# Two expert layers around an attention: how the first layer's result is gathered and summed, and where the second layer's fill stands

## The chip, the cores and the metric

One core of a Trainium2 chip runs the whole program as one launch. The metric is device time in microseconds: the median of three runs of the kernel. A separate, profiled execution gives the trace from which the rows below come; its span runs from the first to the last instruction. TensorE is PE, its weight loads PEld, VectorE is DVE, ScalarE is ACT, GpSimd is POOL, and SyncE is SP. All data is fp32 unless said otherwise.

## The reference

There are 2048 tokens of 128 numbers (8 batches of 256). Three residual steps follow each other:

```
x = x + 0.5 * ffn(layernorm(x))      # layer one
x = x + attention(layernorm(x))
x = x + 0.5 * ffn(layernorm(x))      # layer two, the same weights

ffn(u):   e = floor(u @ wr + br) mod 8            # one of 8 experts for each token
          y = relu(u @ W1[e] + b1[e]) @ W2[e] + b2[e]      # 128 -> 512 -> 128
attention(u):  q = elu(u Wq + bq) + 1;  k = elu(u Wk + bk) + 1;  v = u Wv + bv
               kv = k^T v for each of 16 heads of 8;  a = q kv
               out = (sigmoid(u Wg + bg) * a) Wo + bo
```

## The kernel before, in words

**Tiles.** The tokens are 16 tiles (TT) of 128 rows, token on partition; a batch is two tiles. For an expert layer the rows are sorted by expert into 23 tiles (NT): one of each of the 8 experts (E), and up to 15 extra tiles (NX) for experts with more than 128 rows. A tile of the sorted order has one expert. The weights of the 8 experts lie in `blocks` in SBUF; each extra tile's expert block (578 KB) is copied by a DMA from `blocks` into one of 13 places of a ring, at an index that SP reads from `te` (`weights`, L230).

**Layer one.** DVE computes row statistics and the routing (`route_experts` L785, `route_first` L810), ACT writes the normalized rows (`rows_normal`, L436), and SP writes these to the DRAM tensor `y` in four groups (L251 to 253), waiting for ACT between; the loads of the second weights w2 (L254) stand behind these writes on SP's queue. POOL then gathers the rows of each sorted tile from `y` with 23 indirect DMAs (`gather_rows`, L345), after waiting for the list of sources and for the four writes (L390, L391). PE turns a tile, multiplies by W1 (L581) and W2 (L592); ACT and DVE take turns with bias and relu; DVE scales the result by 0.5 and adds b2 (L1007). SP writes each result tile to the DRAM tensor `sorted0` (L268); between these writes it issues the block copies of the extra tiles, the first four ahead of the loop (EARLY, L262), the rest after the stores of which `t % 3` is not 2 (L269). The attention's weights and biases are loaded by SP ahead of the loop (`attention_loads`, L221).

**Back to token order.** POOL waits for the last ten stores (L394) and then gathers one tile of tokens at a time from `sorted0` with an indirect DMA that adds to its destination, x in SBUF (`add_y`, L353). Sixteen of these, x1 = x + 0.5 y, stand in a hand-written order (L397 to L425) with `root`, the power -0.5 of the variance of a group of rows (L338; groups NORM1 of 2, 2, 2, 2, 4 and 4 tiles), and with `add_bias`, which makes x1 + bo (`x1bo`) for a group (L361).

**Attention.** Ten turns (TURNS) run as a software pipeline over the 8 batches (L1062 for DVE, L679 for PE, L498 for ACT): turn i projects batch i, multiplies keys and values of batch i - 1, and makes the output projection and x2 of batch i - 2. `project_out` (L666) multiplies the gated rows by Wo; DVE adds `x1bo` to the product out of PSUM (L1097). Between, DVE takes steps of a generator `side`: the norm of the rows of later batches (`input_levels` L972, which waits for a group's gathers, then `inverse_root_levels` L744), one level at a call of `next`. In turns 0, 1, 2 and 4 a group's norm is run to its end before the turn closes (SIDE, L1060). PE warms up with three products of 512 columns when the first group is there (`run_warm`, L676).

**Routing of layer two.** It is done in two parts (PARTS, L39): the first HT tiles, whose routing is put beside the last turns as `side` from turn HALF_TURN on (`first_half_routing`, L914, 21 levels), and the rest after the last turn (`route_second`, L873). HT is 8 and HALF_TURN 6. POOL scatters the rows to `sorted1`, one indirect DMA for each of 16 tiles (`dispatch`, L368): the first part after its positions (`routed`) are there, the second after those of the second part. Places with no row must hold a mark, so SP has filled all of `sorted1` from `empty_row` before (L273 to L275), 2990 KB in one DMA; it is issued behind all of layer one's stores on SP's queue, once the gathers of tiles 4 and 5 have landed.

**Layer two** reads the sorted tiles in order (SP, L244), computes as layer one, adds x2 and scatters to the output (POOL, L384).

Of the kernel before, what the change touches and what calls it, by code (L numbers as in the profile page):

```python
# [22 lines left out]
I32, U32 = mybir.dt.int32, mybir.dt.uint32  # L23
ALU = mybir.AluOpType
# [10 lines left out]
NT = E + NX  # L35
HT = TT // 2

# [20 lines left out]
AHEAD = 2  # L58
EARLY = 4


def build(nc, x_d, wq_d, bq_d, wk_d, bk_d, wv_d, bv_d, wg_d, bg_d, wo_d, bo_d,
          wr_d, br_d, w1_d, b1_d, w2_d, b2_d, out_d, sorted_d, y_d):
    ctx = ExitStack()
    with ctx:
# [10 lines left out]
        x1bo = sb("x1bo", [P, TT, D])  # L76
        rows = sb("rows", [P, TT, WIDE])
# [10 lines left out]
        wo, bgh = sb("wo", [P, D]), sb("bgh", [P, 1])  # L88
        bias_rows, bias_hi, bias_mid = sb("bias_rows", [P, 4, D]), sb("bias_hi", [P, 3, D], BF16), sb("bias_mid", [P, 3, D], BF16)
        bias_sel, bias_parts = sb("bias_sel", [P, 3, D]), sb("bias_parts", [P, 3, D], BF16)  # L90
        wrb, brb, wrsum = sb("wrb", [P, D]), sb("brb", [P, 1]), sb("wrsum", [P, 1])
# [81 lines left out]
        x1_in = [sem(f"x1_in{i}") for i in range(len(NORM1))]  # L173
        route_in, b1_in, b2_in, w_in, wa_in = sem("route_in"), sem("b1_in"), sem("b2_in"), [[sem(f"w{i}_in{k}") for k in range(n)] for i, n in ((1, E // 2), (2, E))], sem("wa_in")
# [12 lines left out]
        stored = [[sem(f"f{f}_stored{u}") for u in range(YB)] for f in range(2)]  # L187
        x1bo_ready = sem("x1bo_ready")
        n2_ready, nt_done, nt_copied = sem("n2_ready"), sem("nt_done"), sem("nt_copied")
# [24 lines left out]
        def _(sp):  # L214
# [31 lines left out]
            for e in range(0, E, 2):  # L246
# [17 lines left out]
            attention_loads()  # L264
            late = iter(range(EARLY, NX))
            for t in range(NT):
# [7 lines left out]
            sp.dma_start(sorted_d[1].rearrange("(p k) w -> p k w", p=P),  # L274
                         empty_row[:].rearrange("p (a w) -> p a w", a=1).to_broadcast([P, NT, WIDE])).then_inc(filled, 16)  # L275

# [20 lines left out]
        def _(pool):  # L297
# [54 lines left out]

            def add_y(j):  # L353
# [7 lines left out]
            def add_bias(g):  # L361

                t, m = NORM1[g]
                pool.wait_ge(x1_in[g], 16 * m)
                G.tensor_tensor(x1bo[:, t:t + m, :], xres[:, t:t + m, :],
                                bias_rows[:, 3:4, :].to_broadcast([P, m, D]), ALU.add).then_inc(x1bo_ready, 1)

# [26 lines left out]
            for t in range(NT - YB, NT):  # L394
                pool.wait_ge(stored[0][t % YB], moved(t, YB))
            pool.wait_ge(wa_ready, 1)
            for j in range(5):  # L397
                add_y(j)
            root(FIRST1)
            add_y(5)  # L400
            root(FIRST1 + 1)
            add_y(6)
            add_y(7)
            root(FIRST1 + 2)
            add_y(8)
            add_bias(0)
            add_y(9)
            root(FIRST1 + 3)
            add_y(10)
            add_y(11)  # L410
            add_bias(1)
            add_y(12)
            root(FIRST1 + 4)
            add_y(13)
            add_y(14)
            add_bias(2)
            add_y(15)
            add_bias(3)
            root(FIRST1 + 5)
            add_bias(4)  # L420
            add_bias(5)
            root(FIRST2)
# [10 lines left out]
        def _(act):  # L433
            A = nc.scalar

            def rows_normal(f, b):  # L436
# [61 lines left out]
            for i in range(TURNS):  # L498
# [23 lines left out]
                if i == HALF_TURN + 2:  # L522
                    for b in range(1, B // 2):
                        rows_normal(1, b)
            for b in range(B // 2, B):
                act.wait_ge(rstd_ready, FIRST2 + 2)
                rows_normal(1, b)
# [4 lines left out]
        def _(pe):  # L532
# [142 lines left out]
            pe.wait_ge(x1_in[0], 16 * NORM1[0][1])  # L675
            run_warm(3)  # L676
# [24 lines left out]
        def _(dve):  # L701
# [241 lines left out]
            def attention_weights():  # L943

                dve.wait_ge(wa_in, 16 * 10)
                V.tensor_scalar(wo[:], wo[:], 0.5, None, ALU.mult)
                V.tensor_scalar(bgh[:], bgh[:], 0.5, None, ALU.mult)
                V.memset(minus_one[:], -1.0)
                n = signal(V.tensor_scalar(bias_rows[:, 0:2, :], bias_rows[:, 0:2, :], 1.0, None, ALU.add))
                yield  # L950


                dve.wait_ge(dve_step, n)
                n = signal(V.tensor_copy(bias_hi[:], bias_rows[:, 0:3, :]))
                yield
                dve.wait_ge(dve_step, n)
                n = signal(V.tensor_tensor(bias_rows[:, 0:3, :], bias_rows[:, 0:3, :], bias_hi[:], ALU.subtract))
# [3 lines left out]
                n = signal(V.tensor_copy(bias_mid[:], bias_rows[:, 0:3, :]))  # L961
                yield
                dve.wait_ge(dve_step, n)
                V.tensor_tensor(bias_rows[:, 0:3, :], bias_rows[:, 0:3, :], bias_mid[:], ALU.subtract)
# [3 lines left out]
                V.scalar_tensor_tensor(bias_parts[:], bias_rows[:, 0:3, :], ident32[:, 2:3], bias_sel[:], ALU.mult, ALU.add  # L968
                                       ).then_inc(wa_ready, 1)
                yield  # L970

            def input_levels(g):  # L972

                t, m = NORM1[g]
                dve.wait_ge(x1_in[g], 16 * m)
                tile_stats(1, t, m // 2)
                yield
                n = signal(tile_stats(1, t + m // 2, m // 2))
                yield
                dve.wait_ge(dve_step, n)  # L980
                n = signal(aggregate(1, t, m))
                yield
                dve.wait_ge(dve_step, n)
                add_eps(1, t, m)
                yield
# [76 lines left out]
            for i in range(TURNS):  # L1062
# [53 lines left out]
                if i == TURNS - 2:  # L1116
# [9 lines left out]
                    dve.wait_ge(dve_step, aggregate_of)  # L1126
                    add_eps(2, HT, HT - PER_BATCH)
                    next(side, None)
# [43 lines left out]
```

## Time and profile before

| | us |
|---|---|
| median of 3 runs | 236.11 |
| all three | 235.57, 236.11, 239.92 |
| the profiled execution | 237.44 |
| its span | 235.7 |
| PE busy in the span | 142.0 |
| DVE | 111.2 |
| POOL | 107.7 |
| ACT | 72.7 |

The profiled execution is 237.44 us, its span 235.7: 1.7 us lie around the span. A row of the chain gives start, length, and engine or DMA with the line; a row of a timeline gives start, length, engine, line, operation, what is written from what, a count, and in brackets the idle time ahead of it and what ended it. A row of groups ends with busy time, mean ns of one, and idle time ahead.

### The profile page before, as it was taken

Reading aid. Unit: us, or ns where it says so; the run is one execution under the profiler, and the core shown is the slowest. Engines: PE = TensorE matmul, PEld = TensorE weight load, DVE = VectorE, ACT = ScalarE, POOL = GpSimd, SP = SyncE. Lnnn points to the kernel's source line nnn. Section 1 sums busy time; section 2 is a strip of 40 time slices with the busy share of each in tenths; the row PEclk is TensorE's granted clock in tenths of the full one; section 3 lists DMA queues with packets and bytes.
Section 4 is the critical chain, followed back from the end, with each engine's and each line's share of the span. In section 5 each row is a group of like instructions: output and inputs, shape, how many; then the busy total and the mean of one; then the engine's idle time right before and its main releaser. Section 6 shows DMA issues by size and latency. Waiting matters only on the chain.

```text
span 235.7 us, 3545 instructions
## 1 busy us (share of the span) xinstructions
PE 142.0 (60%) x995; PEld 124.3 (53%) x995; DVE 111.2 (47%) x543; ACT 72.7 (31%) x231; POOL 107.7 (46%) x119
## 2 busy tenths in 40 slices
PE   0011459999998608743886598400006999999920
PEld 0000249999997603432655375200006999999910
DVE  1989504343655202523275768986000546555520
ACT  2055014434342100640443256240002343443400
POOL 8220477773000068871875520277740064645460
PEclk9999999999999975995699979755555899999985
DMA  5956959689875213399111000012827999995000
GB/s 143 307 205 188 285 180 368 137 307 279 313 264 229 87 25 42 101 280 198 22 22 24 0 1 3 1 68 90 314 90 207 331 304 287 304 321 227 14 22 0
DMA packets 29923, 38.85 MB, mean 165 GB/s; under 512 B 3380, under 2 KB 23769, under 8 KB 29904
## 3 DMA queue, kind: packets, MB, share of 16 engines
q1 hardware_dynamic: 25360, 32.88, 42.5%
q0 software_dynamic: 4544, 5.74, 10.7%
q8 instruction: 8, 0.13, 0.2%
q14 instruction: 11, 0.09, 0.1%
HBM read 12.06 MB, written 9.25 MB: 90 GB/s over the span
## 4 chain that ended last, share of the span: by engine, by line
PE 41%; DMA 15%; POOL 15%; DVE 14%; issue 7%; ACT 3%; SPq 1%; POOLq 1%; ACTq 0%; DVEq 0%
PE bank L581 19%; PE bank L592 15%; DMA rows<-sorted,pos 7%; POOL rows L356 7%; POOL sorted L375 5%; PE bank L563 2%; DVE stats L719 2%; DMA xin<-y,source 2%; POOL rs L342 2%; DMA rows<-in_L_attn_x 2%; DVE norm L725 2%; PE bank L552 1%; ACT rows L439 1%; DMA stage<-blocks 1%; DMA sorted<-rows,pos 1%
## 5 line engine op out<-in xcount | busy, mean ns | idle before, releaser
L356 POOL DMA_INDIRECT rows<-sorted,pos x16 | 25.1, 1569 | 31.9 <-DMA sorted<-ybuf 28.3
L384 POOL DMA_INDIRECT out<-ybuf,xin x23 | 22.6, 982 | 31.8 <-DVE ybuf L1013 28.2
L454 ACT ACTIVATE xt<-bank 128x128 f32<-128x128 f32 x46 | 13.0, 286 | 62.0 <-PE bank L563 62.0
L349 POOL DMA_INDIRECT xin<-y,source x23 | 22.4, 973 | 20.4 <-DVE source L934 13.7
L563 PE MATMUL bank<-ident,xin 128*128 128x128 f32 x46 | 13.7, 302 | 26.2 <-DMA xin<-sorted 20.4
L342 POOL TENSOR_TENSOR rs<-var,minus_half 128x2 f32<-128x2 f32 (+4 forms) x10 | 12.2, 1216 | 31.2 <-DVE var L737 31.1
L997 DVE TENSOR_SCALAR hid<-bank,blocks 128x128 f32<-128x128 f32 x32 | 9.0, 344 | 34.0 <-PE bank L581 34.0
L719 DVE BATCH_NORM_STATS2 stats<-rows 128x6 f32<-128x128 f32 x48 | 11.0, 279 | 23.7 <-DMA rows<-sorted,pos 18.5
L563 PEld LDWEIGHTS bank<-ident,xin 128*128 128x128 f32 x46 | 7.1, 154 | 26.8 <-DMA xin<-sorted 21.0
L581 PE MATMUL bank<-xt,blocks 128*128 128x128 f32 x128 | 21.1, 318 | 0.2 <-ACT xt L454 0.2
L581 PE MATMUL bank<-xt,stage 128*128 128x128 f32 x144 | 19.2, 276 | 1.3 <-DMA stage<-blocks 1.0
L581 PEld LDWEIGHTS bank<-xt,blocks 128*128 128x128 f32 x128 | 19.5, 233 | 0.6 <-ACT xt L454 0.5
L439 ACT ACTIVATE rows<-rows,shift,rstd 128x128 f32<-128x128 f32 x32 | 12.6, 480 | 20.3 <-DVE shift L760 20.3
L592 PE MATMUL bank<-stage,hid 128*128 128x128 f32 x144 | 18.7, 275 | 0.0
L581 PEld LDWEIGHTS bank<-xt,stage 128*128 128x128 f32 x144 | 17.5, 192 | 1.6 <-issue 1.6
L482 ACT ACTIVATE norm<-rows,shift,rstd 128x128 f32<-128x128 f32 x16 | 7.0, 490 | 35.9 <-DVE shift L760 35.9
L375 POOL DMA_INDIRECT sorted<-rows,pos x16 | 15.7, 982 | 5.2 <-issue 4.6
L592 PEld LDWEIGHTS bank<-stage,hid 128*128 128x128 f32 x144 | 17.4, 192 | 0.0
L592 PE MATMUL bank<-blocks,hid 128*128 128x128 f32 x128 | 16.9, 275 | 0.0
L592 PEld LDWEIGHTS bank<-blocks,hid 128*128 128x128 f32 x128 | 15.6, 192 | 0.0
L463 ACT ACTIVATE hid<-bank,stage 128x128 f32<-128x128 f32 x40 | 11.4, 368 | 11.4 <-PE bank L581 11.4
L544 PE MATMUL bank<-onehot,ones 128*128 128x64 bf16 (+1 forms) x3 | 0.7, 235 | 23.6 <-DVE onehot L806 23.6
(165 smaller groups left out, 298.9 us busy)
## 6 DMA issues: line engine op xcount, KB each, us to landing
stage<-blocks SPq DMA_DIRECT2D x18, 578.0 KB, 3.8
spare<-blocks SPq DMA_DIRECT2D x12, 578.0 KB, 4.2
sorted<-empty_row SPq DMA_DIRECT2D x1, 2990.0 KB, 14.3
xin<-sorted SPq DMA_DIRECT2D x23, 130.0 KB, 3.3
blocks<-in_L_ffn_W SPq DMA_DIRECT2D x4, 512.0 KB, 8.0
blocks<-in_L_ffn_W SPq DMA_DIRECT2D x8, 256.0 KB, 5.1
sorted<-ybuf SPq DMA_DIRECT2D x23, 64.0 KB, 3.5
rows<-in_L_attn_x SPq DMA_DIRECT2D x4, 256.0 KB, 3.8
```

Of the source, the lines that this page charges most:

```text
L342: G.tensor_tensor(rs0[ln][:, t:t + m], var[ln][:, t:t + m], minus_half[:, t:t + m], ALU.pow).then_inc(pow_ready, 1)
L349: G.indirect_dma_start(xin[:, t % XIN, 0:D], None, y_d, bass.IndirectOffsetOnAxis(ap=source[:, t:t + 1].bitcast(U32), axis=0)).then_inc(xi ...
L356: G.indirect_dma_start(xres[:, j, :], None, sorted_d[0], bass.IndirectOffsetOnAxis(ap=pos[:, j:j + 1].bitcast(U32), axis=0), compute_op=AL ...
L375: G.indirect_dma_start(sorted_d[f], bass.IndirectOffsetOnAxis(ap=pos1[:, j:j + 1].bitcast(U32), axis=0), rows[:, j, :], None).then_inc(dis ...
L384: G.indirect_dma_start(out_d.rearrange("b s d -> (b s) d"), bass.IndirectOffsetOnAxis(ap=xin[:, t % XIN, ID:ID + 1].bitcast(U32), axis=0), ...
L439: ins = A.activation(rows[:, j, 0:D], xres[:, j, :], ACT.Identity, bias=shift[2 * f][:, j:j + 1], scale=rstd[2 * f][:, j:j + 1])
L454: A.activation(xt[:, t % 3], xt_ps[t % 2], ACT.Copy).then_inc(s["xt_copied"], 1)
L463: ins = A.activation(hid[:, t % 3, c, :], h_ps[t % 3][:, c, :], ACT.Relu, bias=w[:, B1 + c:B1 + c + 1])
L563: T(xt_ps[t % 2], xin[:, t % XIN, 0:D], ident32[:]).then_inc(s["xt_done"], 1)
L581: ins = MM(h_ps[t % 3][:, c, :], w[:, W1 + c * P:W1 + (c + 1) * P], xt[:, t % 3], start=True, stop=True)
L592: ins = MM(y_ps[t % 2], hid[:, t % 3, c, :], w[:, W2 + c * D:W2 + (c + 1) * D], start=(c == 0), stop=(c == FC - 1))
L719: ins = V.bn_stats(stats[ln][:, j, :], xres[:, j, :])
```

## The change

- `y` is written by ACT's queue: a group is issued after ACT has issued the rows of the next batch (`rows_to_memory`). SP's four waits and writes are gone, so its w2 loads follow its first loads at once.
- The fill of `sorted1` is issued by SP in the loop of layer one, after the store of tile 14 (FILL_AT), with no wait. The block copies are spread over stores with `t % 4` other than 3.
- `gather_y` is a plain indirect DMA into a new tile `yin`; DVE adds `yin` to x for a group as a first level of `input_levels`, which has one more level for it. `x1bo` and `add_bias` are gone from POOL; the order of its gathers and roots is new.
- The bias bo comes into the output projection by one more product: `bias_parts` holds it twice, and DVE's preparation of the biases runs over 4 rows in place of 3. x2 is the product plus x1.
- HT is 10: the first part has ten tiles, HALF_BATCHES is 5 and HALF_TURN 7.

```
-HT = TT // 2
+HT = 10
+FILL_AT = 14
...
-            + [(2, 0, HT), (2, HT, HT - PER_BATCH), (2, TT - PER_BATCH, PER_BATCH)]
+            + [(2, 0, HT), (2, HT, TT - PER_BATCH - HT), (2, TT - PER_BATCH, PER_BATCH)]
...
-        HALF_BATCHES = B // 2
+        HALF_BATCHES = HT // PER_BATCH
...
-            for g in range(GROUPS):
-                sp.wait_ge(row_ready, (g + 1) * GT // PER_BATCH)
-                sp.dma_start(y_d.rearrange("(t p) d -> p t d", p=P)[:, group(g), :], rows[:, group(g), 0:D]).then_inc(rows_out, 16)
...
             for t in range(NT):
                 sp.wait_ge(L[0]["y_evac"], t + 1)
                 sp.dma_start(sorted_d[0][t * P:(t + 1) * P, :], ybuf[:, t % YB, :]).then_inc(stored[0][t % YB], 16)
-                for x in islice(late, 0 if t % 3 == 2 else 1):
+                for x in islice(late, 0 if t % 4 == 3 else 1):
                     weights(0, x)
-            sp.wait_ge(x1_in[2], 16 * NORM1[2][1])
-            sp.dma_start(sorted_d[1]..., empty_row...).then_inc(filled, 16)
+                if t == FILL_AT:
+                    fill()
...
                 G.indirect_dma_start(
-                    xres[:, j, :], None, sorted_d[0],
-                    bass.IndirectOffsetOnAxis(ap=pos[:, j:j + 1].bitcast(U32), axis=0),
-                    compute_op=ALU.add).then_inc(x1_in[norm1_of(j)], 16)
+                    yin[:, j, :], None, sorted_d[0],
+                    bass.IndirectOffsetOnAxis(ap=pos[:, j:j + 1].bitcast(U32), axis=0)).then_inc(y_in[norm1_of(j)], 16)
...
+            def rows_to_memory(g):
+                act.wait_ge(row_ready, (g + 1) * GT // PER_BATCH)
+                act.dma_start(y_d.rearrange("(t p) d -> p t d", p=P)[:, group(g), :], rows[:, group(g), 0:D]).then_inc(rows_out, 16)
             for b in range(B):
                 rows_normal(0, b)
+                if b % 2 == 0 and b > 0:
+                    rows_to_memory(b // 2 - 1)
+            rows_to_memory(GROUPS - 1)
...
+                MM(o_ps.rearrange("p t n -> p (t n)"), ones16[:, 0:P], bias_out[:], start=True, stop=False)
                 for j in range(PER_BATCH):
-                    ins = MM(o_ps[:, j, :], gat[:, k, j * P:(j + 1) * P], wo[:], start=True, stop=True)
+                    ins = MM(o_ps[:, j, :], gat[:, k, j * P:(j + 1) * P], wo[:], start=False, stop=j == PER_BATCH - 1)
...
-                dve.wait_ge(x1_in[g], 16 * m)
+                dve.wait_ge(y_in[g], 16 * m)
+                V.tensor_tensor(xres[:, t:t + m, :], xres[:, t:t + m, :], yin[:, t:t + m, :], ALU.add
+                                ).then_inc(x1_ready, 1)
+                yield
+                dve.wait_ge(x1_ready, g + 1)
                 tile_stats(1, t, m // 2)
...
-                    dve.wait_ge(x1bo_ready, norm1_of(PER_BATCH * c) + 1)
-                    V.tensor_tensor(xres[:, v, :], o_ps, x1bo[:, v, :], ALU.add).then_inc(x2_ready, 1)
+                    V.tensor_tensor(xres[:, v, :], o_ps, xres[:, v, :], ALU.add).then_inc(x2_ready, 1)
```

The order on POOL, with g for a gather, r for a root and b for a bias sum of a group:

```
before  g0-4 r1 g5 r2 g6 g7 r3 g8 b0 g9 r4 g10 g11 b1 g12 r5 g13 g14 b2 g15 b3 r6 b4 b5
after   g0-4 r1 g5 g6 r2 g7 g8 r3 g9 g10 g11 r4 g12 g13 g14 g15 r5 r6
```

## Rows read from the trace of the kernel before

**Rows 1.** Windows by stage: busy us (instructions) by engine, granted clock, DMA share, GB/s.
```profile
98.00:111.00 13.00, 5.52 (x26) 3.73 (x25) 4.47 (x21) 4.27 (x13) 6.68 (x7) 0.79 1.07 255
134.00:154.00 20.00, 13.21 (x64) 9.91 (x64) 16.21 (x100) 9.92 (x26) 3.26 (x3) 0.81 0.01 2
```

**Rows 2.** The chain that ended last, in order of time.
```profile
26.74 5.15 DMA xin<-y,source
...
40.97 0.89 PE bank L581 x8
...
77.58 1.13 PE bank L581 x8
...
81.74 1.55 DMA sorted<-ybuf
...
84.14 1.59 POOL rows L356
...
98.50 10.77 DMA rows<-sorted,pos
```

**Rows 3.** Timeline of SP's queue.
```profile
16.40 4.97 SPq L253 DMA_DIRECT2D y<-rows  x4
...
32.63 5.22 SPq L235 DMA_DIRECT2D stage<-blocks  x4
...
45.99 0.50 SPq L235 DMA_DIRECT2D stage<-blocks  x1
...
74.33 0.50 SPq L235 DMA_DIRECT2D stage<-blocks  x1
...
97.32 0.59 SPq L274 DMA_DIRECT2D sorted<-empty_row  x1
```

**Rows 4.** The page's list of DMA issues: count, KB each, us to landing.
```profile
sorted<-empty_row SPq DMA_DIRECT2D x1, 2990.0 KB, 14.3
```

**Rows 5.** Groups of POOL's instructions on two tiles: shortest, median, longest ns.
```profile
L356 POOL DMA_INDIRECT rows<-sorted,pos x16: 1530/1566/1606, 84.1 to 124.6; - x16
...
L349 POOL DMA_INDIRECT xin<-y,source x23: 947/952/1447, 26.7 to 54.9; - x23
```

**Rows 6.** Timelines of PE, DVE and POOL in the attention.
```profile
89.36 5.49 PE L538 MATMUL bank<-blocks,ident 128*128 128x512 f32 x6 [7.97 <-DMA rows<-sorted,pos]
...
101.05 0.16 DVE L754 TENSOR_TENSOR varh<-rsq,varh 128x2 f32<-128x2 f32 x1
...
110.72 0.72 POOL L342 TENSOR_TENSOR rs<-var,minus_half 128x2 f32<-128x2 f32 x1 [5.61 <-DVE var L737]
...
120.68 0.48 DVE L719 BATCH_NORM_STATS2 stats<-rows 128x6 f32<-128x128 f32 x2
...
123.98 0.46 DVE L719 BATCH_NORM_STATS2 stats<-rows 128x6 f32<-128x128 f32 x2
...
127.81 0.49 DVE L719 BATCH_NORM_STATS2 stats<-rows 128x6 f32<-128x128 f32 x2 [2.57 <-DMA rows<-sorted,pos]
...
129.07 0.27 PE L627 MATMUL bank<-ones,bias_parts 128*128 128x256 bf16 x1
...
130.98 2.48 POOL L365 TENSOR_TENSOR x1bo<-rows,bias_rows 128x512 f32<-128x512 f32 x2
...
131.02 1.23 DVE L751 TENSOR_TENSOR rsq<-rs 128x4 f32<-128x4 f32 x1 [0.76 <-POOL rs L342]
132.29 1.19 DVE L754 TENSOR_TENSOR varh<-rsq,varh 128x4 f32<-128x4 f32 x1
```

**Rows 7.** Timelines of DVE and POOL at the last x2 sum and the dispatches.
```profile
152.09 0.42 DVE L1097 TENSOR_TENSOR rows<-bank,x1bo 128x256 f32<-128x256 f32 x1
...
152.72 0.17 DVE L861 CAST pos<-posf 128x8 int32<-128x8 f32 x1
...
153.71 1.07 POOL L375 DMA_INDIRECT sorted<-rows,pos  x1 [0.78 <-issue]
...
162.31 0.17 DVE L902 CAST pos<-posf 128x8 int32<-128x8 f32 x1
```

More of the change, by code:

```diff
@@ L75, in build @@
         norm = sb("norm", [P, TT, D])
-        x1bo = sb("x1bo", [P, TT, D])
+        yin = sb("yin", [P, TT, D])
         rows = sb("rows", [P, TT, WIDE])
@@ L88, in build @@
         wo, bgh = sb("wo", [P, D]), sb("bgh", [P, 1])
-        bias_rows, bias_hi, bias_mid = sb("bias_rows", [P, 4, D]), sb("bias_hi", [P, 3, D], BF16), sb("bias_mid", [P, 3, D], BF16)
-        bias_sel, bias_parts = sb("bias_sel", [P, 3, D]), sb("bias_parts", [P, 3, D], BF16)
+        bias_rows, bias_hi, bias_mid = sb("bias_rows", [P, 4, D]), sb("bias_hi", [P, 4, D], BF16), sb("bias_mid", [P, 4, D], BF16)
+        bias_sel, bias_parts = sb("bias_sel", [P, 4, D]), sb("bias_parts", [P, 5, D], BF16)
+        bias_out = bias_parts[:, 3:5, :].rearrange("p a n -> p (a n)")
         wrb, brb, wrsum = sb("wrb", [P, D]), sb("brb", [P, 1]), sb("wrsum", [P, 1])
@@ L167, in build @@
         TURNS = B + 2
-        HALF_BATCHES = B // 2
+        HALF_BATCHES = HT // PER_BATCH
         HALF_TURN = HALF_BATCHES + 2
         x_in = [sem(f"x_in{i}") for i in range(GROUPS)]
-        x1_in = [sem(f"x1_in{i}") for i in range(len(NORM1))]
+        y_in = [sem(f"y_in{i}") for i in range(len(NORM1))]
         route_in, b1_in, b2_in, w_in, wa_in = sem("route_in"), sem("b1_in"), sem("b2_in"), [[sem(f"w{i}_in{k}") for k in range(n)] for i, n in ((1, E // 2), (2, E))], sem("wa_in")
@@ L187, in build @@
         stored = [[sem(f"f{f}_stored{u}") for u in range(YB)] for f in range(2)]
-        x1bo_ready = sem("x1bo_ready")
+        x1_ready = sem("x1_ready")
         n2_ready, nt_done, nt_copied = sem("n2_ready"), sem("nt_done"), sem("nt_copied")
@@ L265, in _, with fill @@
             late = iter(range(EARLY, NX))
+            def fill():
+                sp.dma_start(sorted_d[1].rearrange("(p k) w -> p k w", p=P),
+                             empty_row[:].rearrange("p (a w) -> p a w", a=1).to_broadcast([P, NT, WIDE])).then_inc(filled, 16)
             for t in range(NT):
@@ L351, in gather_rows, with gather_y @@
                     bass.IndirectOffsetOnAxis(ap=source[:, t:t + 1].bitcast(U32), axis=0)).then_inc(xin_ready[0][t % XIN], 16)
-            def add_y(j):
+            def gather_y(j):
                 G.indirect_dma_start(
-                    xres[:, j, :], None, sorted_d[0],
-                    bass.IndirectOffsetOnAxis(ap=pos[:, j:j + 1].bitcast(U32), axis=0),
-                    compute_op=ALU.add).then_inc(x1_in[norm1_of(j)], 16)
[L361 to L366, printed above, removed]
+                    yin[:, j, :], None, sorted_d[0],
+                    bass.IndirectOffsetOnAxis(ap=pos[:, j:j + 1].bitcast(U32), axis=0)).then_inc(y_in[norm1_of(j)], 16)
             def dispatch(p, first=0, last=TT):
@@ L395, in _ @@
                 pool.wait_ge(stored[0][t % YB], moved(t, YB))
-            pool.wait_ge(wa_ready, 1)
             for j in range(5):
-                add_y(j)
+                gather_y(j)
             root(FIRST1)
-            add_y(5)
+            gather_y(5)
+            gather_y(6)
             root(FIRST1 + 1)
-            add_y(6)
-            add_y(7)
+            gather_y(7)
+            gather_y(8)
             root(FIRST1 + 2)
-            add_y(8)
-            add_bias(0)
-            add_y(9)
+            gather_y(9)
+            gather_y(10)
+            gather_y(11)
             root(FIRST1 + 3)
[L409 to L412, printed above, removed]
+            gather_y(12)
+            gather_y(13)
+            gather_y(14)
+            gather_y(15)
             root(FIRST1 + 4)
[L414 to L418, printed above, removed]
             root(FIRST1 + 5)
-            add_bias(4)
-            add_bias(5)
             root(FIRST2)
@@ L522, in _ @@
                 if i == HALF_TURN + 2:
-                    for b in range(1, B // 2):
+                    for b in range(1, HALF_BATCHES):
                         rows_normal(1, b)
-            for b in range(B // 2, B):
+            for b in range(HALF_BATCHES, B):
                 act.wait_ge(rstd_ready, FIRST2 + 2)
@@ L953, in attention_weights @@
                 dve.wait_ge(dve_step, n)
[L954 removed]
+                n = signal(V.tensor_copy(bias_hi[:], bias_rows[:]))
                 yield
                 dve.wait_ge(dve_step, n)
[L957 removed]
+                n = signal(V.tensor_tensor(bias_rows[:], bias_rows[:], bias_hi[:], ALU.subtract))
                 V.tensor_scalar(bias_sel[:], bias_hi[:], ident32[:, 0:1], None, ALU.mult)
@@ L967, in attention_weights @@
                 dve.wait_ge(dve_step, n)
-                V.scalar_tensor_tensor(bias_parts[:], bias_rows[:, 0:3, :], ident32[:, 2:3], bias_sel[:], ALU.mult, ALU.add
+                V.scalar_tensor_tensor(bias_parts[:, 0:4, :], bias_rows[:], ident32[:, 2:3], bias_sel[:], ALU.mult, ALU.add)
+                V.scalar_tensor_tensor(bias_parts[:, 4, :], bias_rows[:, 3, :], ident32[:, 2:3], bias_sel[:, 3, :], ALU.mult, ALU.add
                                        ).then_inc(wa_ready, 1)
@@ L1126, in _ @@
                     dve.wait_ge(dve_step, aggregate_of)
-                    add_eps(2, HT, HT - PER_BATCH)
+                    add_eps(2, HT, TT - PER_BATCH - HT)
                     next(side, None)
```

8 lines of the change are left out of this document (3 added, 5 removed).

## The prediction

> **What bounds the kernel now.** One core, so no die to compare; I went from the windows by stage to the chain of waits, then to the timelines of SP's queue and of the engines around the places where the chain leaves TensorE. The windows [rows 1] show a stretch, 82 to 154 us, in which no engine is full: the x1 gathers and the attention. From 98 to 111 us the DMA engines are full (share 1.07) while PE is busy for 5.5 us of 13. The chain [rows 2] names it: a gather issued at 98.50 takes 10.77 us, beside the 2990 KB fill of the second layer's sorted rows, which SP starts at 97.32 [rows 3] and which lands 14.3 us later [rows 4]. Behind it GpSimd sets the pace: 16 accumulating gathers of 1.57 us each [rows 5] and six bias sums, in order with the roots that each group of rows needs. The layers themselves are bound by PE, two groups of 0.89 us and a transpose, 1.89 us a tile [rows 2].
>
> **The change part by part.** All times are those of the profiled execution (237.44 us, span 235.7); the median of the runs shown, 236.11, is 1.33 less, and the forecast is given on the median.
>
> *Start.* SP no longer waits for the normalized rows before the w2 loads; they go out from about 8 us and not from 21.4, the end of the four y writes [rows 3]. ACT gets four issues, each about the 0.50 us of a block's issue [rows 3]: some 2.2 us behind its activations, so the last y write goes out near 23.6 and lands, by the 1.55 us of the last store [rows 2] or double that, at 25 to 27. The first gather goes out at 26.74 [rows 2], so this costs nothing, at worst 0.5. That gather lands after 5.15 us now, among the w2 loads; the last store, which has the engines to itself, lands in 1.55 [rows 2]. I take 1.7 off the start of layer one (0 to 2).
>
> *SP's queue in layer one.* The first block copy goes out at 32.63 [rows 3], when the last w2 load is in; then the biases, ready at about 27, decide, and with some 1.5 us until SP has read the index it goes at 28.5, 4.1 earlier. From there to the fifth block 13.4 us (45.99), to the fifteenth 28.3 more (74.33), with 15 stores between; the new pattern has two stores fewer ahead of it, about 1.4 us. So the last block goes out at 28.5 + 13.4 + 26.9 = 68.8 instead of 74.33. PE's first product of the last tile stands at 77.58; by 40.97 + 18 x 1.89 it could be at 75.0, and the late blocks are the 2.6 us between [rows 2]. With 1.7 at the start, PE ends 4.3 earlier, the last store would go out at 77.4 and not 81.74.
>
> *The fill.* It follows store 14: issued at 70.0, it lands at 84.3 by its 14.3 us [rows 4]. Eight stores follow it on the same queue. A gather on another queue was held 10.77 us by it, so I let the stores land behind it, with some 1.4 us of their own: 85.7, where the last one lands at 81.74 + 1.55 = 83.3 now and the first gather follows 0.85 later [rows 2]. GpSimd's gathers of y wait for all of them: the start of the gathers moves by **+2.4**, from 84.14 to 86.5. Ends: -3.8 if the stores pass the fill, +4.5 if the 8 stores take 0.45 each on top. By the Trainium skill, DMA: Bandwidth & Descriptors, Queues, rings and completion order, each engine takes one ring's descriptors in order, and turns by packets between rings. By the turns a gather on a ring of its own would keep about half its speed beside the fill, and the 10.77 us speak against that; by the order within a ring the stores wait, and the sum would be the same as here.
>
> *Gathers and sums.* A plain gather stands in the trace at 0.95 us of GpSimd, an accumulating one at 1.57, both with 0.30 after them [rows 5]. GpSimd from the first gather to the root of turn 2: 16 x 1.25 + 0.5 (the longest first one) + five roots of 0.72 (110.72 [rows 6]) to 1.04 with gaps, 4.7 = 25.2 us, then 0.8 of short VectorE steps: 26.0 at least, where DVE begins turn 3 at 120.68 [rows 6], 36.5 after 84.14. At most 33.4: only the stall of 5.6 (110.72 [rows 6]) goes, 2.5 of sums come. By the turns: the first pair of rows is taken to land 1 us sooner (0 to 1.5; no plain gather with the DMA engines idle is in this trace). PE's warm-up of 5.49 us from 89.36 [rows 6] follows that landing and would end at 93.9, where the transposes of batch 0 now wait for their norm until 95.6: some 1.6 us earlier, which puts its q at 10.8 after the first gather. A turn with nothing beside it is 3.3 us (120.68 to 123.98 [rows 6]); turns 0, 1 and 2 carry a group's sum (0.42 for 256 columns by the x2 sum [rows 7], up to 0.84 for 512), statistics, root and short steps, 5.4, 5.1 and 6.5 us. That makes 27.8, near the GpSimd end since the gathers have just run out: **-8.7**.
>
> *Turn 4.* VectorE waits 2.57 us for the last group's gather (127.81), and two short steps take 1.23 and 1.19 us beside the bias sum of 512 columns on GpSimd that is gone, where such a step takes 0.16 beside a gather [rows 6]. These 4.7 us go, a sum of 0.7 comes: **-4.0** (-4.8 to 0). Such a loss is what the Trainium skill gives in SBUF — State Buffer, Who interferes with whom: a two-input VectorE step is shut out by a GpSimd step that reads SBUF; the pair of rows agrees, and the new sums, which have two such inputs, meet only short roots.
>
> *Rest of the attention.* Each output projection gets one more product of 0.27 us (129.07 [rows 6]), eight in all: +2.2 at most, +1.0 taken, since PE is busy 13.2 us of 20 [rows 1]. The idle stretch of turn 4 let the clock fall (0.81 granted over 134 to 154, so in part the lower level of 1.2 GHz [rows 1]); about 1.5 us of half-speed turn go with it. The routing of the first part starts one turn later; a short wait for its ranks and the root of ten columns add about 1.3. Together **+0.8** (-1.5 to +3).
>
> *First part of ten tiles.* Now the last x2 sum starts at 152.09, positions stand at 152.9 and GpSimd dispatches at 153.71 [rows 7]. With the later start some seven of the 21 routing steps remain after that sum: 2.5 us in place of 0.8, **+1.7** (0.5 to 2.5). The 16 dispatches behind run at the same pace; the second routing's positions were there at 162.5 [rows 7], before the ninth dispatch (153.71 + 2.02 + 7 x 1.28 = 164.7), so having ten first hides nothing. The second layer, PE-bound, does not move.
>
> Sum: +2.4 - 8.7 - 4.0 + 0.8 + 1.7 = **-7.8**, 237.44 to 229.6 and **228.3** on the median.
>
> **The rivals.** (1) *The stores are not held by the fill* (their packets mix with it): for it that a store amid block copies lands in a few us; against it the 10.77. Then the start of the gathers moves -3.8 and not +2.4: 222.1. (2) *VectorE is the bound and the gathers were half hidden*: VectorE is busy 16.2 of 20 us from 134 to 154 [rows 1], and its sums are new work; for it that load, against it the 2.57 us that it waited for a gather. The stretch then keeps the upper 33.4 us, turn 4 gains 4.0: +2.4 - 3.1 - 4.0 + 0.8 + 1.7 = -2.2: 233.9. (3) *The fill is late and nothing is hidden, slower*: SP does not gain its 4.1 us, since the loads ahead of it now run beside the input, and the fill goes out at 74. It lands at 88.3, the eight stores and GpSimd's start 4.4 later: 92.7, +8.6. With the small gains of rival 2 (-3.1 - 4.0) and the upper ends of the rest of the attention (+3) and the routing (+2.5) the sum is +7.0: 243.1. It decides once the fill is issued after about 72 us. (4) *The fill still meets the gathers*, moved but not hidden: this needs gathers not waiting for the stores, and they do wait; it is left with rival 3.
>
> **How the numbers follow.** The forecast has 0.57 (own range 225 to 231.5), rival 1 0.22, rival 2 0.15, rival 3 0.04, the rest to either side. A measurement of this kernel tells about 2%, 4.7 us, from no change: below 231.4 is faster. The forecast's upper edge lies there, rival 2 beyond it: faster 0.84, same 0.12, slower 0.04. The range reaches rival 1 and most of rival 2: 220.5 to 233.5.
>
> **What would show it.** Right: the first block copy on SP near 28.5 us and no late blocks at the last tiles; the fill issued near 70 and the last stores landing only with it; gathers of 0.95 us; no VectorE wait of several us on a gather in turns 1 to 4; short steps of 0.16 throughout; PE at full clock through the turns; 2 to 3 us between the last x2 sum and the first dispatch. Wrong: stores landing within 3 us of their issue while the fill runs (rival 1); DVE without gaps and turns of more than 5 us (rival 2); a fill issued after 72 us, or the first gather of y after 90 (rival 3).

## The result, and the profile after

The changed kernel takes **224.50 us** (median of 4 runs, 223.21 to 225.33) against 236.07 for the kernel before on the same chip: ratio 0.9518, 95% interval 0.9465 to 0.9571. The forecast was 228.3, the range 220.5 to 233.5. The profiled execution after is 225.33 us with a span of 223.6, where 237.44 and 235.7 stood: the span is 12.1 shorter, the forecast's sum was 7.8.

Timeline of SP's queue after, with [rows 3] as its counterpart:

```profile
28.59 5.25 SPq L237 DMA_DIRECT2D stage<-blocks  x4
...
67.00 0.50 SPq L237 DMA_DIRECT2D stage<-blocks  x1
...
68.30 1.69 SPq L267 DMA_DIRECT2D sorted<-empty_row  x1
70.03 11.18 SPq L272 DMA_DIRECT2D sorted<-ybuf  x8
```

The chain that ended last, after, around the last store, against [rows 2]:

```profile
28.98 3.69 DMA xin<-y,source
...
80.78 3.84 DMA sorted<-ybuf
85.38 0.95 POOL yin L357
```

The fill lands 15.0 us after its issue, by the page's list of DMA issues after:

```profile
sorted<-empty_row SPq DMA_DIRECT2D x1, 2990.0 KB, 15.0
```

The fill is in at 83.30. The last store, issued at 80.78, lands at 84.62, 1.32 behind the fill, although alone it needs 1.55 [rows 2]. By this the fill sets when the gathers of y begin (85.38, where 84.14 stood); `fill_idle` below tests it.

Timeline of POOL after: the first gather, the roots of turns 2 and 4, and the first dispatch:

```profile
85.38 0.95 POOL L357 DMA_INDIRECT yin<-sorted,pos  x1 [29.17 <-DMA sorted<-ybuf]
...
110.79 1.04 POOL L343 TENSOR_TENSOR rs<-var,minus_half 128x4 f32<-128x4 f32 x1 [0.32 <-DVE var L732]
120.02 1.01 POOL L343 TENSOR_TENSOR rs<-var,minus_half 128x4 f32<-128x4 f32 x1 [8.18 <-DVE var L732]
...
141.51 1.06 POOL L368 DMA_INDIRECT sorted<-rows,pos  x1 [2.86 <-issue]
```

Timeline of DVE before, with [rows 6]: the statistics with which turns 5 and 7 and the last stretch (turns 8 and 9) begin:

```profile
133.95 0.46 DVE L719 BATCH_NORM_STATS2 stats<-rows 128x6 f32<-128x128 f32 x2
...
142.28 0.48 DVE L719 BATCH_NORM_STATS2 stats<-rows 128x6 f32<-128x128 f32 x2
...
146.30 0.46 DVE L719 BATCH_NORM_STATS2 stats<-rows 128x6 f32<-128x128 f32 x2
```

Timeline of DVE after: the statistics with which turns 3, 5 and 7 and the last stretch begin, the sum and the short steps of turn 4, and the last x2 sum [rows 6, 7]:

```profile
112.54 0.48 DVE L714 BATCH_NORM_STATS2 stats<-rows 128x6 f32<-128x128 f32 x2
...
116.95 0.69 DVE L972 TENSOR_TENSOR rows<-rows,yin 128x512 f32<-128x512 f32 x1
...
121.06 0.16 DVE L746 TENSOR_TENSOR rsq<-rs 128x4 f32<-128x4 f32 x1 [1.05 <-POOL rs L343]
121.26 0.16 DVE L749 TENSOR_TENSOR varh<-rsq,varh 128x4 f32<-128x4 f32 x1
...
121.89 0.45 DVE L714 BATCH_NORM_STATS2 stats<-rows 128x6 f32<-128x128 f32 x2
...
128.82 0.45 DVE L714 BATCH_NORM_STATS2 stats<-rows 128x6 f32<-128x128 f32 x2
...
133.02 0.48 DVE L714 BATCH_NORM_STATS2 stats<-rows 128x6 f32<-128x128 f32 x2
...
138.14 0.41 DVE L1096 TENSOR_TENSOR rows<-bank,rows 128x256 f32<-128x256 f32 x1
```

Each step of the span is the distance between two such rows, before and after:

| step | predicted | before | after | measured |
|---|---|---|---|---|
| first gather of y | +2.4 | 84.14 | 85.38 | +1.24 |
| from there to turn 3 | -8.7 | 36.54 | 27.16 | -9.38 |
| turn 4 (statistics to statistics) | -4.0 | 9.97 | 6.06 | -3.91 |
| turn 5 to the last x2 sum | +0.8 | 18.14 | 16.25 | -1.89 |
| last x2 sum to first dispatch | +1.7 | 1.62 | 3.37 | +1.75 |
| dispatches and layer two | 0 | 81.99 | 82.09 | +0.10 |

With turn 3, which kept its length (3.30, then 3.29), they add up to -12.1. Three of the five priced terms stand within 0.7 us; the first and the fourth were mis-sized, by 1.2 and 2.7. The first step is known to about 1 us only: in the traces of six kernels that differ only from there on, the first gather stands between 84.43 and 86.39.

In the fourth, turns 5 and 6 are 1.40 us shorter (8.33 before, 6.93 after), turn 7 is 0.18 longer and the last stretch 0.67 shorter. The windows of the kernel before show TensorE's clock there, by turn from turn 5 (busy us and instructions of PE, PEld, DVE, ACT and POOL, then granted clock, DMA share, GB/s):

```profile
133.80:137.20 3.40, 1.79 (x6) 1.19 (x7) 2.65 (x15) 3.27 (x9) 0.00 (x0) 0.85 0.00 0
137.20:142.30 5.10, 5.02 (x24) 3.91 (x23) 3.40 (x23) 1.97 (x5) 1.65 (x1) 0.77 0.01 2
142.30:146.10 3.80, 3.55 (x22) 2.84 (x22) 3.02 (x18) 2.17 (x6) 0.00 (x0) 1.00 0.02 4
146.10:152.10 6.00, 2.85 (x16) 1.97 (x14) 5.54 (x41) 2.60 (x7) 0.49 (x1) 0.81 0.01 1
```

The same windows after:

```profile
121.70:124.90 3.20, 2.35 (x13) 1.45 (x12) 2.71 (x15) 3.05 (x9) 0.00 (x0) 1.00 0.01 3
124.90:128.70 3.80, 3.72 (x24) 2.88 (x24) 2.65 (x15) 2.19 (x6) 0.00 (x0) 1.00 0.00 0
128.70:133.00 4.30, 3.75 (x24) 2.95 (x24) 3.36 (x22) 1.70 (x4) 1.95 (x1) 1.00 0.02 4
133.00:138.10 5.10, 2.61 (x18) 1.69 (x16) 4.93 (x36) 3.95 (x10) 0.46 (x1) 0.97 0.01 2
```

The window of turn 6 holds 24 products on PE both times: 5.02 us of them at a granted clock of 0.77, 3.72 at 1.00.

### The profile page after: what moved, and what is told of

The parts are those of the page before. It is cut to its first block, busy times and chain, and to the rows that moved or that the text cites. A ratio compares the mean times of both kernels' runs of the same rounds, so it can differ in the third digit from the quotient of the medians.

```text
span 223.6 us, 3554 instructions
## 1 busy us (share of the span) xinstructions
PE 137.3 (61%) x1003; PEld 121.4 (54%) x1003; DVE 112.7 (50%) x550; ACT 72.7 (33%) x231; POOL 92.6 (41%) x113
## 4 chain that ended last, share of the span: by engine, by line
PE 45%; DVE 20%; POOL 13%; DMA 8%; issue 7%; ACT 2%; SPq 2%; POOLq 1%; ACTq 0%; DVEq 0%
PE bank L575 20%; PE bank L586 18%; POOL sorted L368 5%; POOL rs L343 3%; POOL yin L357 3%; PE bank L557 3%; DVE norm L720 2%; DVE stats L714 2%; DMA rows<-in_L_attn_x 2%; DMA sorted<-ybuf 2%; DMA xin<-y,source 2%; DVE mv L727 2%; PE bank L546 1%; DMA sorted<-rows,pos 1%; ACT norm L476 1%
## 5 line engine op out<-in xcount | busy, mean ns | idle before, releaser
L357 POOL DMA_INDIRECT yin<-sorted,pos x16 | 15.7, 979 | 33.3 <-DMA sorted<-ybuf 29.2
L343 POOL TENSOR_TENSOR rs<-var,minus_half 128x2 f32<-128x2 f32 (+3 forms) x10 | 11.6, 1159 | 30.6 <-DVE var L732 30.6
L575 PE MATMUL bank<-xt,blocks 128*128 128x128 f32 x128 | 21.7, 325 | 0.0
L575 PEld LDWEIGHTS bank<-xt,blocks 128*128 128x128 f32 x128 | 20.2, 240 | 0.3 <-ACT xt L448 0.3
L538 PE MATMUL bank<-onehot,ones 128*128 128x128 bf16 (+2 forms) x3 | 0.7, 232 | 26.5 <-DVE onehot L801 26.5
```

Of the source, the lines that this page charges most:

```text
L343: G.tensor_tensor(rs0[ln][:, t:t + m], var[ln][:, t:t + m], minus_half[:, t:t + m], ALU.pow).then_inc(pow_ready, 1)
L357: G.indirect_dma_start(yin[:, j, :], None, sorted_d[0], bass.IndirectOffsetOnAxis(ap=pos[:, j:j + 1].bitcast(U32), axis=0)).then_inc(y_in[ ...
L575: ins = MM(h_ps[t % 3][:, c, :], w[:, W1 + c * P:W1 + (c + 1) * P], xt[:, t % 3], start=True, stop=True)
```

## The experiments

All are edits of the changed kernel, and their ratios are to the kernel before on the same chip; that of the change is 0.9518. The runs are from several chips, so the ratios compare better than the times. Where a run's time doesn't tell it from the change, its trace was read from first gather to first dispatch (56.13 us after).

**Where the fill stands.** Three kernels take it out of the loop of layer one. `fill_after` puts it where it was, behind the first three groups of gathers; `fill_idle` waits for the last group:

```
-                if t == FILL_AT:
-                    fill()
+            sp.wait_ge(y_in[2], 16 * NORM1[2][1])     # fill_idle: y_in[5], NORM1[5]
+            sp.dma_start(sorted_d[1]..., empty_row...).then_inc(filled, 16)
```

> The changed kernel with the fill at its old place, behind the landing of tiles 4 and 5, amid the y gathers. The first gather goes out near 82.2, 3.2 us earlier, but a gather is then held some 8 us longer, as before the change; with plain gathers and full clock lost for a turn I expect 5 to 6 us on top, net 2 to 3 us slower than the changed kernel (227). If moving the fill was the whole gain, this run stands near the kernel before (234 or more).

Measured: 223.16 us (222.76 to 224.53), ratio 0.9444 (0.9388 to 0.9501). A miss: undoing this part was to cost 2.5 us and the kernel is, if anything, faster. POOL's timeline of that run:

```profile
80.95 0.94 POOL L354 DMA_INDIRECT yin<-sorted,pos  x1 [25.16 <-DMA sorted<-ybuf]
...
101.97 0.71 POOL L340 TENSOR_TENSOR rs<-var,minus_half 128x2 f32<-128x2 f32 x1 [2.53 <-DVE var L729]
...
109.04 1.04 POOL L340 TENSOR_TENSOR rs<-var,minus_half 128x4 f32<-128x4 f32 x1 [1.40 <-DVE var L729]
```

and its chain:

```profile
98.48 7.45 DMA yin<-sorted,pos
```

The fill goes out at 90.44 and holds this gather for 7.45 us, where the first ones of the changed kernel, with idle DMA engines, land in 2.5 (median of four). But it costs less than before: from the first gather to the root of turn 2 are 28.09 us instead of the 25.41 of the changed kernel, so the stall costs 2.7, where the kernel before waited 5.61 at one root [rows 6]. That plain gathers are further ahead of their use is the likely reason; the missing bias sums and the new order on GpSimd are in this run too. The gathers begin 4.43 earlier (80.95 for 85.38), and the first dispatch follows at 139.75 instead of 141.51. By one trace of each, this part of the change costs 1.8 us; the times, whose intervals overlap, do not resolve it.

> The changed kernel with the fill issued only when the last group of y gathers has landed, about 112 us, in a stretch where the DMA engines move next to nothing. My theory: the fill has nobody to hold there and is done by 127 us, long before the first dispatch at 141; the last stores land near 81.3, the first gather of y goes out near 82.2 instead of 85.4, and the run is 3 us faster (221.3). The rival: the last stores were slow for another reason (SP's own lateness); then the first gather moves by less than 1 us and the time stays at 224.

Measured: 220.87 us (219.35 to 221.46), ratio 0.9329 (0.9269 to 0.9388), below the whole interval of the change. First gather 81.34, fill issued at 108.05, root of turn 2 at 106.74, first dispatch 137.47, which is 56.13 behind the first gather, as in the changed kernel. The expected gain was 3 us; in the trace it is 4.0, and all of it the start of the gathers. The fill in layer one is hidden from the gathers, but not from the stores they wait for.

`fill_early` puts the fill ahead of the loop, between the first four block copies and the attention's loads:

```
+            sp.dma_start(sorted_d[1]..., empty_row...).then_inc(filled, 16)
             attention_loads()
...
-                if t == FILL_AT:
-                    fill()
```

> The changed kernel with the fill issued after the first four block copies, ahead of the attention's loads, instead of behind store 14. My theory: the fill holds the last stores, which land at 84.6 us though the last one could be issued at 79.6; with the fill gone from there they land near 81.2, the first gather of y goes out near 82 instead of 85.4 and the run is 3 to 3.5 us faster (221.2), if PE meets no late row tile or block in layer one. The rival that stores and fill mix: the first gather moves by less than 1 us. A second rival: the fill holds the gathers of sorted rows and the block copies early in layer one, PE waits there, and the gain is given back (224 to 228).

Measured: 232.49 us (230.06 to 233.46), ratio 0.9775 (0.9696 to 0.9855): slower than the change, by the mechanism of its second rival, and beyond the 224 to 228 of that. SP's queue:

```profile
34.04 0.72 SPq L263 DMA_DIRECT2D sorted<-empty_row  x1
34.80 8.30 SPq L226 DMA_DIRECT2D wa<-in_L_attn_Wq  x1
```

and its chain, in which a gather of rows and a block copy are held:

```profile
35.39 10.22 DMA xin<-y,source
...
53.56 11.07 DMA stage<-blocks
...
90.63 1.54 DMA sorted<-ybuf
```

TensorE waits for both; the first gather of y moves to 92.94, and the span is 8.1 longer. The last store, with nothing beside it, is back at 1.54.

**What holds the stores.** `stores_act` issues the eight stores behind the fill from ACT's queue:

```
-            for t in range(NT):
+            for t in range(FILL_AT + 1):      # SP; the rest by ACT, two tiles late
...
+                    if f == 0 and t - 2 > FILL_AT:
+                        store(t - 2)
```

> The changed kernel with the stores of tiles 15 to 22 issued on ACT's queue instead of behind the fill on SP's. If it is the order within one queue that holds the stores, they land 2 to 3 us after their issue, the first gather of y goes out near 82 instead of 85.4, and the run is 3 us faster (221.5). If the fill holds any transfer, on whichever queue, as the 10.8 us gather of the kernel before suggests, the stores land only near the fill's end and the time stays within 1 us (224.5).

Measured: 225.22 us (224.75 to 226.13), ratio 0.951 (0.9452 to 0.9568), no difference. Its chain:

```profile
80.17 4.94 DMA sorted<-ybuf
85.11 0.03 issue
...
85.88 0.94 POOL yin L357
```

The fill, issued at 68.89, took 15.9 us and was in at 84.79; the last store landed 0.32 later. So the order within SP's queue isn't what holds them. By the Trainium skill, DMA: Bandwidth & Descriptors, Issuing engines are not separate DMA queues, a transfer runs on the same 16 engines whoever issues it, and a second issuer saves issuing time only. The trace agrees: the last store took 4.94 us on ACT's queue and 3.84 on SP's.

**The y rows.** `y_rows_sp` lets SP write the four groups of y ahead of the w2 loads again; `idle_rows_sp` is that with the fill of `fill_idle`:

```
+            for g in range(GROUPS):           # SP, ahead of the w2 loads
+                sp.wait_ge(row_ready, (g + 1) * GT // PER_BATCH)
+                sp.dma_start(y_d...[:, group(g), :], rows[:, group(g), 0:D]).then_inc(rows_out, 16)
...
-                    rows_to_memory(b // 2 - 1)
-            rows_to_memory(GROUPS - 1)
```

> The changed kernel with the normalized rows written from SP's queue again, ahead of the w2 loads. SP's first block copy goes back to 32.6 us, 4 us later, and the fill to about 72.3. My theory: the fill sets when the gathers of y start, so these 4 us pass on in full and the run takes 228 to 228.5. The rival: PE's end of layer one sets it, which moves by 1 to 2 us only: 226.

Measured: 231.65 us (229.38 to 232.18), ratio 0.9775 (0.9698 to 0.9851), 7 us more where 3.5 to 4 were expected. SP's queue, whose copies and fill go out 4.4 and 5.9 us later than in the changed kernel:

```profile
33.03 5.05 SPq L237 DMA_DIRECT2D stage<-blocks  x4
...
74.22 0.89 SPq L270 DMA_DIRECT2D sorted<-empty_row  x1
```

The first gather is 6.2 later, at 91.62.

> The y rows are written from SP's queue ahead of the w2 loads again, as in the run that did that alone (6.2 us later first gather, 7 us), and the fill waits for the last gather of y, so that no store follows it. If the 6 us are the block copies' own lateness (first copy near 33, last near 72.5, TensorE waiting for the last blocks), they stay about as they stood before the change: the first gather near 84.1 (81.3 with both edits of the changed kernel's kind), so some 3 of the 6 remain, 223.5 to 224.5. Rival: the lateness is all passed on, 6 us: 227. Rival: without the fill the move of the rows is worth nothing: 221.

Measured: 222.48 us (221.25 to 223.99), ratio 0.945 (0.9389 to 0.9512). First gather 82.38, 1.04 behind that of `fill_idle`; in time it is 1.6 us by the medians, which come from two chips, and 2.9 by the ratios. Both are less than the theory had (84.1 and 223.5 to 224.5) and more than the second rival's nothing. So in the trace some 5 of the 6 us are the fill's, issued behind the last block copies: without it layer one takes up most of a late queue. The two parts of the change belong together: the rows had to leave SP's queue because the fill was put on it.

**Gathers and sums.** `accum` brings back the gathers that add, without VectorE's sums:

```
-                    yin[:, j, :], None, sorted_d[0],
+                    xres[:, j, :], None, sorted_d[0],
...
+                    compute_op=ALU.add).then_inc(y_in[norm1_of(j)], 16)
...
-                V.tensor_tensor(xres[:, t:t + m, :], xres[:, t:t + m, :], yin[:, t:t + m, :], ALU.add
```

> The changed kernel with the accumulating form of the gathers put back, and without VectorE's sums; everything else is as changed. My theory: GpSimd's issue sets the pace, 0.6 us more for each of 16 gathers, 9.9 us until the root of turn 2, so turn 3 starts some 8 us later and the run takes 231 to 233 us. The rival, VectorE as the bound: the sums that go, 2.5 us, pay for half of it and the run is at most 3 us slower (227).

Measured: 231.00 us (230.56 to 232.91), ratio 0.977 (0.9699 to 0.984), 6.5 more. The root of turn 2 stands at 117.32 and not 110.79, with gathers of this kind:

```profile
85.85 1.59 POOL L357 DMA_INDIRECT rows<-sorted,pos  x1 [29.70 <-DMA sorted<-ybuf]
```

0.6 us more for each of sixteen would be 9.6. From the first gather to the root of turn 2 it is 6.1 (31.47 for 25.41), since GpSimd with plain gathers waits twice for VectorE ahead of a root (1.67 and 0.69), and VectorE's sums are saved. In `accum` GpSimd waits for VectorE ahead of none of these roots: its issue is the pace there, not VectorE.

**The clock.** `pe_pause` gives POOL two memsets of a buffer that is free by then, ahead of the root of turn 4:

```
+            step(G.memset(stage[:], 0.0))
+            step(G.memset(stage[:, 0:6500], 0.0))
             root(FIRST1 + 5)
```

> The changed kernel with two memsets on GpSimd, some 12 us of work on a tile that is free then, ahead of the root of the last group in turn 4, so that PE has to wait about 4 us there as in the kernel before. Theory of the clock: the granted clock falls below 1.00 in turns 5 and 6, and the two together, 7.0 us in the changed kernel, take 8.3 to 8.5 as in the kernel before; the run is later by the pause and about 1.4 us more. If the turns were longer before for another reason, they stay at 7.0 us and the run is later by the pause alone.

Measured in a single run: 231.69 us, span 229.9. The root moves from 120.02 to 125.44, of which 1.01 is a later first gather (86.39), so the memsets delay it by 4.41. PE's timeline shows the pause, and its windows by turn what follows:

```profile
128.21 0.69 PE L616 MATMUL bank<-ident,norm 128*128 128x128 f32 x2 [4.72 <-ACT norm L478]
...
132.37 1.01 PE L634 MATMUL bank<-wa,nt_sb 128*128 128x256 f32 x2
...
133.32 0.60 PE L634 MATMUL bank<-wa,nt_sb 128*128 128x256 f32 x2
```

```profile
127.20:130.90 3.70, 2.37 (x7) 1.50 (x8) 2.68 (x15) 3.27 (x9) 0.00 (x0) 0.50 0.01 2
130.90:136.00 5.10, 5.02 (x25) 3.84 (x24) 2.73 (x14) 1.97 (x5) 0.00 (x0) 0.78 0.00 0
136.00:140.20 4.20, 3.65 (x23) 2.85 (x23) 3.26 (x21) 1.70 (x4) 1.95 (x1) 1.00 0.01 4
```

After an idle stretch of 4.72 us PE is granted half its clock (1.2 GHz) until about 133; turns 5 and 6 take 8.78 us instead of 6.93, and turn 7, at full clock, its 4.2 again. The window of the second has the 5.10 us, the 5.02 of PE and nearly the clock of that of the kernel before. So a late root costs its lateness, and then 1.85 us more: from first gather to first dispatch are 62.41 us, 6.28 more than in the changed kernel, and 4.41 and 1.85 make 6.26. The kernel before lost 1.40 in the same two turns behind shorter pauses, 1.84 and 2.32 us, and not the 4 us that was expected here; the second of them:

```profile
134.84 0.44 PE L620 MATMUL bank<-ident,norm 128*128 128x128 f32 x2 [2.32 <-ACT norm L482]
```

**Bias product and first part.** `no_bias` is about the product of bo; `ht8` and `fill_idle_ht8` set the first part to eight tiles, with the fill in layer one or late; `after_again` is the changed kernel beside two of them.

```
-HT = 10
+HT = 8
```

```
-                MM(o_ps.rearrange("p t n -> p (t n)"), ones16[:, 0:P], bias_out[:], start=True, stop=False)
```

> The changed kernel without the output projection's bias product (bo is left out of the result). The prediction charged the eight products of 0.27 us with 1.0 us of the 2.2 that they sum to. Theory: TensorE waits in these turns, so they are hidden: within 0.5 us of the changed kernel, 224 to 225. Rival: they lie on the chain of each turn: 2.2 us less, 222.3.

> The changed kernel as it is, on the same chip as the two runs beside it, to compare them by: 224.5 us, 0.95 of the kernel before.

Measured: 224.00 us (223.85 to 224.52) without the product, 223.88 (223.70 to 225.38) with it; first gather to first dispatch 56.00 and 56.38 (56.13 in the first trace of the changed kernel). The eight products are hidden.

> The changed kernel with a first part of eight tiles instead of ten. My theory: the ten tiles cost 1.7 us between the last x2 sum and the first dispatch and hide nothing behind it, so this run is 1.7 us faster than the changed kernel (222.8 on its median of 224.5), with the first dispatch 1.6 us after the last x2 sum instead of 3.4. The rival: ten tiles were needed so that the second routing is ready in time; then GpSimd has a gap before its ninth dispatch and the run is no faster, or slower by that gap.

Measured: 223.53 us (223.03 to 224.59), ratio 0.9446 (0.939 to 0.9503). The first dispatch follows the first gather after 54.88 us, and not 56.13; POOL's timeline:

```profile
85.49 0.94 POOL L357 DMA_INDIRECT yin<-sorted,pos  x1 [29.57 <-DMA sorted<-ybuf]
...
140.37 1.05 POOL L368 DMA_INDIRECT sorted<-rows,pos  x1 [0.76 <-issue]
```

No dispatch waits: the last goes out at 160.16, not 161.41. The last x2 sum and the window of the last stretch:

```profile
138.77 0.42 DVE L1096 TENSOR_TENSOR rows<-bank,rows 128x256 f32<-128x256 f32 x1
```

```profile
132.90:138.70 5.80, 2.26 (x17) 1.48 (x15) 5.34 (x38) 2.48 (x7) 0.41 (x1) 1.00 0.01 1
```

The first dispatch follows that sum after the expected 1.60, and not 3.37. But the last stretch has 5.80 us again, as in the kernel before (5.79) and not 5.12, although the clock granted in it is 1.00: with ten tiles some of the routing's steps leave this stretch and stand behind the last x2 sum. The trace gives ten tiles a price of 1.25 us; the times alone (1.0 lower, intervals that overlap) don't resolve it.

> The fill is issued when all y gathers have landed (as in the run that did that alone, 4.5 us under the changed kernel on its time) and the first routing part has eight tiles again (1 to 1.7 us under it alone). If the two gains come from different stretches (the start of the gathers, and the step from the last x2 sum to the first dispatch) they add: 219 to 219.8 us, 5.0 to 5.8 under the changed kernel, the first dispatch near 136.4 in the profile. If the earlier dispatches meet the fill (issued at 108, 14.3 us) or the first part still waits for the same steps, the eight tiles add nothing: 220.9. Rival: the fill now delays the first dispatches of the second layer, 222 or more.

Measured: 219.65 us (219.17 to 219.83), ratio 0.9342 (0.9297 to 0.9387): 4.2 below `after_again`, and the fastest of all kernels here. First gather 81.12, first dispatch 135.98, 54.86 between them, so the 1.27 us stand in the trace again. The time is the expected 219 to 219.8, but the 5.0 to 5.8 under the changed kernel did not come. That the two gains add in time isn't shown: its ratio is that of `fill_idle`, 0.9329, which ran on another chip.

## Why the prediction was right, and where not

**Start of the gathers, +2.4, measured +1.24.** The mechanism is right: the stores land with the fill, 1.32 behind it where 1.4 was taken. The mis-sized term is the time of the fill's issue, 68.30 and not 70.0, with 15.0 us of landing for 14.3: the last block copy went out at 67.00 and not 68.8. Half of these 1.8 us came ahead of the fifth copy (41.09), half behind it. Two steps on the way were wrong and cost nothing, since the fill lay over them. The 1.7 us off the start of layer one did not come. The first row gather did land earlier, and TensorE turns its tile at 30.31, where 31.94 stood:

```profile
30.31 0.48 PE L557 MATMUL bank<-ident,xin 128*128 128x128 f32 x1 [3.60 <-DMA xin<-y,source]
```

But TensorE turns two tiles ahead of its first product with W1, and the second gather landed only at 32.67 (28.98 + 3.69): that product starts at 32.98, where 32.84 stood. And the last store went out at 80.78, not 77.4. `fill_idle`, which removes the cover, shows what layer one really gained: the gathers begin 2.8 earlier than before (81.34 for 84.14), not 3.8 as rival 1 had it (and 4.3 as the steps of the prediction add up: 81.74 to 77.4). Rival 1 itself is refuted: the eight stores behind the fill take 4.2 us and more to land, and on ACT's queue, in `stores_act`, 4.9 and more.

The rule of the ring that the prediction cited beside this step gave the right sum for a reason that doesn't carry it: stores on another queue were held as well.

**Gathers and sums, -8.7, measured -9.38.** Right in its steps: gathers of 0.95 with 0.30 between, 27.16 us to turn 3 where 27.8 was taken, sums of 0.42 to 0.69. `accum` shows the part of the gather's kind: 6.5 us in time, 6.1 of the 9.39 that went up to the root of turn 2 (34.80 before, 25.41 after). The other 3.3 are the stall behind the fill, the bias sums and the order on GpSimd together. What the prediction did not separate is that stall, which it counted inside this term as gone by the move. `fill_after` shows that with the rest of the change the old place costs 2.7 up to that root, not 5.6, and the move bought these for 4.4 of a later start. Rival 2 is refuted: VectorE waits for the roots and still reaches turn 3 at the early end of the bounds.

**Turn 4, -4.0, measured -3.91.** Right as written: no wait for a gather, short steps of 0.16 where 1.23 and 1.19 stood [rows 6], and a sum of 0.69. It is not the gather's kind that counts here: `accum`, with the dear gathers but without the bias sums and in the new order, has 5.26 us for this turn and short steps of 0.16. The short steps agree with the rule that the prediction took from the Trainium skill, SBUF — State Buffer, Who interferes with whom: with GpSimd's bias sums gone, the loss is gone.

**Rest of the attention, +0.8, measured -1.89.** This is the term that failed, in size and in sign. Of its three parts the clock was put at -1.5 and is about right: turns 5 and 6 are 1.40 shorter, and `pe_pause` gives 1.85 for a longer pause. The bias product was charged 1.0 and is worth nothing (`no_bias`). The prediction had the row for it: PE busy 13.2 us of 20 [rows 1] says that a product of 0.27 finds room. And 1.3 were charged for the ranks and the root of ten columns, where ten tiles gain: VectorE waits only 0.40 us for that root, which takes GpSimd 1.95, and turn 7 takes 4.20 where 4.02 stood, but the last stretch is 0.67 shorter. That is not the clock, although 0.97 was granted there for 0.81: `ht8` has 1.00 there and 5.80 us. The steps that the prediction saw moved behind the last x2 sum were priced there and not taken off here.

**First part of ten tiles, +1.7, measured +1.75.** Right as a step: `ht8` has 1.60 there again. But `ht8` and `fill_idle_ht8` give back 1.25 and 1.27 in all, since ten tiles save some 0.5 ahead of that sum. That the ninth dispatch does not wait in either was foreseen too.

**Rival 3** (a fill issued late makes it slower) did not come; `y_rows_sp` is its condition with a fill at 74.22 and the first gather at 91.62, near the 92.7 worked out. But the gathers' gain stood, and it still took 231.65, below the kernel before.

So most of the change's 11.6 us are the cheaper gathers, GpSimd without its bias sums, and what the two stop delaying. The fill's new place is a loss of 4 us against a later one, and by the traces of 1.8 against the old one. No run undoes the bias sums, the order on GpSimd or the spacing of the block copies by itself, so their shares stay open.

## What to carry to other kernels

A large transfer with no user for a long time belongs in a stretch in which nothing waits for a transfer, and issuing the small ones from another queue doesn't take them out of its way; look for the place after the last short transfer, not before. Before a stall is priced as gone, ask which other edit of the same change hides it already. And where a pause of TensorE goes, count the clock behind it too: here 1.85 us for a pause of 4.72. And where steps are moved along the chain, count them in both places.

## What had not been expected of the hardware

In these runs a fill in flight held the queue that issued it, and not only the transfers. In `fill_early` the load behind it takes SP 8.30 us to issue, where the same load takes 0.59 in the changed kernel. In the changed kernel, one store's issue behind the fill takes 5.736 us; in the kernel before and in `fill_idle`, with no store behind the fill, none took over 1.52, and in `stores_act`, on ACT's queue beside the fill, none over 1.25. Rows by tile of SP's issues in the changed kernel from 66 us on (count, then shortest, median and longest ns):

```profile
L272 SPq DMA_DIRECT2D sorted<-ybuf x9: 430/708/5736, 67.5 to 80.8; - x9
L267 SPq DMA_DIRECT2D sorted<-empty_row x1: 1688/1688/1688, 68.3 to 68.3; - x1
```

How much a small transfer on a queue of its own is held by this fill is far from even shares: 7.45 us for a row gather that takes 2.5, 4.94 for a store that takes 1.54. Whether its data or only its completion is late, these runs don't tell.
